# Causal attention of the first stage: bf16 parts and a loop over sequences against fp32 heads on masked, transposed tiles and a hand-ordered pipeline over sequences

## The chip, the core and the metric

The kernel runs on one core of one Trainium2 chip. The metric is the device time of one launch in microseconds. Before the change it is 8197.84 us, the median of 3 runs (8193.8 to 8207.55). One launch is a whole small network: eight stages follow one another, each closed by a barrier of all engines, and the change lies in the first of them.

## The reference

An input of 8 sequences of 512 tokens with 128 features goes through four blocks of a token mixer and a feed-forward part. The part that the change touches is causal attention with 16 heads of 8 features (`AH`, `AD`), on a layer-normed copy of the input:

```
q = layernorm_over_8(x @ Wq.T split into 16 heads) * qln_w + qln_b      (and k in the same way, with kln)
v = x @ Wv.T
p = softmax over k <= q of (q . k / sqrt(8))         512 x 512 scores of each of 16 heads and 8 sequences
x_out = x + (p @ v, heads side by side) @ Wu.T
```

All of it is fp32. Everything after this stage (local attention layers, a state space convolution, experts, banded attention, more experts, a memory and a last feed-forward part) is left alone by the change.

## The kernel before

`causal_attention` (from line 294) has a setup block and a main block. In the main block five engines run at the same time: GpSimd builds the convolution kernels of a later stage (`build_kernels`, lines 118 to 162), SyncE loads and stores for that, and TensorE, ScalarE and VectorE do the attention in a hardware loop over the 8 sequences. The block ends when the slowest of the engines has ended.

One turn of the loop is one sequence, and its steps follow one another. The sequence is turned by TensorE (L360), projected to k, q and v (L364), and VectorE takes mean and variance of each head of 8 features, the reciprocal root with a Newton step, gain and bias (L484 to L513). Then each fp32 number is written as three bf16 parts (h, m, l): VectorE splits (L518 to L527), ScalarE copies parts (L462), so that a head becomes 48 bf16 columns, whose product over 48 rows gives the fp32 score. TensorE turns these columns (`turn`, L376), ScalarE and VectorE copy the result to SBUF (L466, L531, L532).

After that the scores of the 16 heads are made twice. The first time queries lie on the partitions: `L393` makes a block of scores and `L394` adds the causal mask by a product with an identity; VectorE reduces each of four pieces of a head to its maximum (L541). Two halves of PSUM (`1536 * (h % 2)`) take turns, so TensorE is one head ahead. The maxima are split in bf16 parts as well, join the query columns and are turned again (L544 to L550, L376). The second time keys lie on the partitions (`st`, L410 and L411), the maximum is already subtracted by the three added rows, ScalarE takes the exponential (L472), and `av` multiplies with V in fp32 (L422), where a column of ones in `Vp` gives the sum of a row. The four groups of heads lie in four strips of 32 PSUM partitions. At the end the result is turned back (L434), divided (L557, L559), turned (L438) and projected (L442), and L562 adds it to `X`.

Waits are semaphore counts in the loop variable, and TensorE takes up sequence b + 1 only behind its last product of sequence b.

Two other stages serve as yardsticks later. The local attention (lines from 760) makes fp32 products on strips of the array: in L815 and L782 the weights are 32 columns wide and four products side by side go to four strips of columns, and L803 uses 64 rows by 32 columns. The banded attention (`def scores`, L1478 and L1482) makes scores of a head group from 32 rows and 128 columns, four row groups in turn, in the form that the change takes over:

```
for g in range(4):
    m = nc.tensor.matmul(psS[:, g, i * NK:(i + 1) * NK], qb[32 * g:32 * g + 32, ...], kT[32 * g:32 * g + 32, ...], start=False, ..., tile_position=(32 * g, 0))
```

## Time and profile before

| | |
|---|---|
| median of 3 runs | 8197.84 us (8193.8 to 8207.55) |
| profiled execution: its time / its span | 8198.14 us / 8196.3 us |
| mean granted clock of TensorE over the span | 0.833 of 2.4 GHz |
| attention block in it | first load of ScalarE at 50.3 us, last addition to `X` ends at 1323.8 us |
| next block's first instruction | 1324.7 us |
| GpSimd's work in the block | ends with the store of the kernels issued at 324.3 us |

The page gives the busy time of each engine and, in 40 slices, the clock that TensorE was granted. 1.00 is 2.4 GHz and 0.50 is 1.2 GHz; a number between is a mean over stretches at either. A busy TensorE means that matmuls were in flight, not that the array was full. An fp32 product is executed as two matmul instructions, each here called a pass: the 32 products of one call of the banded `scores` stand in the trace as 64. A pass by the trace lasts until its result is out, so of a batch of passes the distance to the start of the next batch is the throughput and the length of the last one its tail.

### The profile page before, as it was taken

How to read it: one execution, taken by the hardware profiler on the slowest of the kernel's cores; microseconds unless marked ns; L12 is line 12 of the kernel's file. 1: busy time of each engine (PE TensorE's matmuls, PEld its weight loads, DVE VectorE, ACT ScalarE, POOL GpSimd, SP SyncE). 2: the span in 40 equal slices, each digit the busy share in tenths (PEclk: the TensorE clock that was granted, in tenths of full speed). 3: DMA queues.
4: the chain of work that ended last, by engine and by line, in shares of the span. 5: the costliest groups of instructions: out<-in, count | busy, mean ns of one | idle time of the engine just before them, and what ended most of it. 6: DMA issues, size and time to landing. Idle time of an engine off the chain costs nothing. (4 is left out here: it accounts for less than half of the span.)

```text
span 8196.3 us, 165027 instructions
## 1 busy us (share of the span) xinstructions
PE 6489.1 (79%) x67387; PEld 3658.0 (45%) x67387; DVE 4962.8 (61%) x7815; ACT 2659.9 (32%) x3814; POOL 2737.7 (33%) x1501
## 2 busy tenths in 40 slices
PE   4878877997997997997997996969996789835533
PEld 1333333554554554554554554845554544413422
DVE  5343343995995995995995993024345444454566
ACT  1222222553553553553553551024442221111111
POOL 6400002773773773773773770000000022200000
PEclk7767867999999999999998996569997799855555
DMA  0000000000000000000000002200000000000000
GB/s 13 2 0 0 0 0 23 10 8 22 10 8 21 10 9 21 10 9 21 10 9 21 10 9 77 102 25 0 0 0 4 20 0 0 0 7 0 3 0 10
DMA packets 164618, 103.56 MB, mean 13 GB/s; under 512 B 120547, under 2 KB 142834, under 8 KB 162866
## 3 DMA queue, kind: packets, MB, share of 16 engines
q1 hardware_dynamic: 164050, 94.96, 4.0%
q8 instruction: 482, 7.90, 0.4%
q14 instruction: 86, 0.70, 0.0%
HBM read 66.82 MB, written 2.42 MB: 8 GB/s over the span
## 5 line engine op out<-in xcount | busy, mean ns | idle before, releaser
L1026 POOL TENSOR_TENSOR Lrn<-Lss,Lmhalf 128x16 f32<-128x16 f32 x384 | 1119.2, 2915 | 539.4 <-DVE Lss L942 539.4
L782 PE MATMUL LpsT<-Luw,LxsT 128*32 128x512 f32 x6144 | 836.4, 606 | 58.7 <-issue 34.9
L1032 POOL TENSOR_TENSOR Lra<-Lra,Lrn 128x1024 f32<-128x1024 f32 x384 | 730.6, 1903 | 45.5 <-POOL Lrn L1026 30.4
L873 ACT ACTIVATE LU<-LpsT 128x512 f32<-128x512 f32 x768 | 456.4, 594 | 562.6 <-PE LpsT L782 562.5
L938 DVE TENSOR_REDUCE Lss<-Lsq 128x16 f32<-128x1024 f32 x384 | 466.2, 1214 | 158.8 <-ACT Lsq L869 155.3
L960 DVE TENSOR_TENSOR Lra<-Lra,Lrb 128x1024 f32<-128x1024 f32 x384 | 468.2, 1219 | 6.5
L1044 POOL TENSOR_TENSOR Lpr<-Lpr,Lrden 128x1024 f32<-128x1024 f32 x192 | 365.1, 1902 | 287.6 <-DVE Lrden L1004 287.6
L770 PE MATMUL LpsK<-Lwqk,LxsT 128*128 128x512 f32 x768 | 396.7, 641 | 48.9 <-ACT LkT L890 38.4
L815 PE MATMUL LpsO<-LU,LPT 128*32 128x128 f32 x12288 | 403.0, 275 | 30.7 <-DVE LPT L982 27.1
L803 PE MATMUL LpsU<-LkT,LqT 64*32 64x64 f32 x24576 | 426.3, 219 | 0.0
L1372 DVE SCALAR_TENSOR_TENSOR Ehg<-EpsUG,Egb,Eus 102x512 f32<-102x512 f32 x256 | 192.1, 750 | 385.6 <-ACT Eus L1307 358.7
L815 PEld LDWEIGHTS LpsO<-LU,LPT 128*32 128x32 f32 x12288 | 355.5, 111 | 156.8 <-issue 121.8
L1790 POOL TENSOR_TENSOR Cus<-Cus,Cgl 128x512 f32<-128x512 f32 x128 | 162.1, 1266 | 773.3 <-DVE Cus L1855 773.3
L770 PE MATMUL LpsQ<-Lwqk,LxsT 128*128 128x512 f32 x768 | 390.4, 632 | 36.1 <-ACT LqT L878 15.5
L803 PEld LDWEIGHTS LpsU<-LkT,LqT 64*32 64x32 f32 x24576 | 384.8, 109 | 63.0 <-issue 46.5
L643 POOL MEMSET Lmhalf<- 128x32 f32 x1 | 0.1, 124 | 1000.5 <-POOLq L24 1000.5
L554 DVE COPY AOT<-ApsB 128x512 f32<-128x512 f32 x32 | 22.1, 691 | 502.5 <-PE ApsB L422 502.5
L422 PE MATMUL ApsB<-APT,AVp 128*32 128x512 f32 (+3 forms) x1024 | 308.8, 453 | 0.0
L869 ACT ACTIVATE Lsq<-LpsK 128x1024 f32<-128x1024 f32 x192 | 196.7, 1024 | 304.0 <-PE LpsK L770 304.0
L770 PEld LDWEIGHTS LpsK<-Lwqk,LxsT 128*128 128x128 f32 x768 | 137.4, 198 | 327.9 <-ACT LkT L890 207.8
L472 ACT ACTIVATE APT<-ApsA 128x512 f32<-128x512 f32 (+1 forms) x384 | 174.3, 527 | 332.3 <-PE ApsA L411 332.3
L541 DVE TENSOR_REDUCE Anm<-ApsA 128x1 f32<-128x128 f32 (+3 forms) x512 | 215.4, 483 | 106.0 <-PE ApsA L394 106.0
(542 smaller groups left out, 13446.7 us busy)
## 6 DMA issues: line engine op xcount, KB each, us to landing
Rtoep<-Kernels SPq DMA_DIRECT2D x8, 4096.0 KB, 12.9
Lwqk<-L_ffn_Wqkv SPq DMA_DIRECT2D x7, 1024.0 KB, 5.0
Lxs<-XF SPq DMA_DIRECT2D x50, 128.0 KB
Lxs<-XF SPq DMA_DIRECT2D x50, 127.0 KB
LxsA<-LXA SPq DMA_DIRECT2D x48, 128.0 KB
LxsA<-LXA SPq DMA_DIRECT2D x48, 127.0 KB
LPT<-L_ffn_Wqkv SPq DMA_DIRECT2D x7, 512.0 KB, 5.8
Lpr<-L_ffn_Wo SPq DMA_DIRECT2D x7, 512.0 KB, 6.4
```

The source lines that it names most:

```text
L422: m = nc.tensor.matmul(psB[r:r + 32, (g % 2) * 512 + kj * P:(g % 2) * 512 + 512], Vp[:, kj, h, :], PT[:, h % 2, o:o + n], start=(kj == 0), ...
L541: m = nc.vector.tensor_reduce(nm[:, qi, h:h + 1], psA[:, o:o + n], AX.X, ALU.max, negate=True)
L770: m = nc.tensor.matmul(psX[:, n * 512:(n + 1) * 512], xsT[:, par, j, :], wqk[:, c0:c0 + 512], start=True, stop=True)
L782: m = nc.tensor.matmul(psT[32 * q:32 * q + 32, :], xsT[:, par, j, 32 * n:32 * n + 32], uw[:, q, :, :], start=True, stop=True, tile_positio ...
L803: m = nc.tensor.matmul(psU[32 * q:32 * q + 32, o:o + 64], qT[r:r + 64, hp, 32 * wd:32 * wd + 32], kT[r:r + 64, hp, 32 * wd:32 * wd + 64], ...
L815: m = nc.tensor.matmul(psO[32 * wd:32 * wd + 32, 0:D], PT[:, j % 2, o:o + 32], U[:, t, u, g * D:(g + 1) * D], start=(g == 0 and half == 1) ...
L873: nc.scalar.activation(U[:, j, n, :], psT[:], ACT.Copy).then_inc(S["u_copied"], 1)
L938: nc.vector.tensor_reduce(ss[:, 16 * s:16 * s + 16], sq[:, s * 1024:(s + 1) * 1024].rearrange("p (h d) -> p h d", d=LD), AX.X, ALU.add).th ...
L960: nc.vector.tensor_tensor(ra[:, s], ra[:, s], rb[:, s], ALU.add).then_inc(S[add], 1)
L1026: nc.gpsimd.tensor_tensor(rn[:, 16 * s:16 * s + 16], ss[:, 16 * s:16 * s + 16], mhalf[:, 16 * s:16 * s + 16], ALU.pow).then_inc(S["rn_read ...
L1032: nc.gpsimd.tensor_tensor(A, A, bcast(rn[:, 16 * s:16 * s + 16], 2, LD), ALU.mult).then_inc(S[nrm], 1)
L1044: nc.gpsimd.tensor_tensor(pr[:, j % 2], pr[:, j % 2], bcast(rden[:], 2, 64), ALU.mult).then_inc(S["p_ready"], 1)
```

## The change

The stage is written anew. Nothing is split into bf16 parts: scores are products of fp32 heads. `Wq` and `Wk` are centred once on TensorE (`centre_weights`), so that the mean over 8 features drops out; projections come out with features on the partitions, and the variance of each head is a product of the squares with `c_mean`. `heads` (ScalarE) writes, for each j of four, a copy of the normalised queries and keys in which only every fourth head is kept (`own` is the mask) and the others are zero, plus a bias; 32 partitions then hold one head of the four masked ones, and one free partition row takes the maximum against a row of ones.

Scores of two heads at a time go to `psS` (two banks), scores of four heads at a time to `psP` (four banks), V products to `psO` (one bank) and everything else takes turns in one bank `psM`; `order` numbers its uses, and a use waits until the one before has been read. The mask is put into a bank first, by a product with start set, and the score products add to it. In `mix` only the first product of a bank has its start flag set; the others add or, where nothing was written yet, write.

The loop over sequences is written out in the program, as 11 iterations of 12 steps, and an iteration holds four sequences at once: `new` (projection and norm), `now` (scores for the maximum), `old` (scores for the exponential, V) and `out` (division, projection out). GpSimd's work, and all other stages, stay as they are. The setup block loads 14 arrays in place of 10 and clears `nmp` and `V`.

```diff
--- before.py
+++ after.py
...
+        xT = sb("xT", [P, 512]); qc = sb("qc", [P, 2, 512]); sq = sb("sq", [P, 2, 512]); qn = sb("qn", [P, 2, 512])
+        vr = sb("vr", [P, 2, 4, AH]); sd = sb("sd", [P, 2, 4, AH]); nt = sb("nt", [P, 2, 4, AH]); rx = sb("rx", [P, 2, 4, P])
+        qm = sb("qm", [P, 3, 4, 512]); km = sb("km", [P, 3, 4, 512]); V = sb("V", [P, 3, 4, AH, 32])
+        nA = sb("nA", [P, 4, 4, 4]); nO = sb("nO", [P, 4, 4, 3]); nmp = sb("nmp", [P, 4, 4, P])
+        PT = sb("PT", [P, 2, 4, 512]); OT = sb("OT", [P, 2, 4, 512])
+        rd = sb("rd", [P, 4, 4]); on = sb("on", [P, 4, P]); oT = sb("oT", [P, 512])
+        psS = ps("psS", [P, 2, 512]); psP = ps("psP", [P, 4, 512]); psO = ps("psO", [P, 512]); psM = ps("psM", [P, 512])
...
+        order = {("w", 0): 0}
+        for it in range(-1, B + 2):
+            for what, b in (("nm0", it - 1), ("x", it + 1), ("q", it + 1), ("k", it + 1), ("nm1", it - 1), ("v", it + 1), ("var", it + 1), ("nm2", it - 1), ("o0", it - 2),
+                            ("rq", it + 1), ("rk", it + 1), ("nm3", it - 1), ("o1", it - 2), ("o2", it - 2), ("o3", it - 2), ("ot", it - 2), ("y", it - 2)):
+                if has(b):
+                    order[(what, b)] = len(order)
...
+                nc.vector.memset(nmp[:], 0.0)
+                nc.vector.memset(V[:], 0.0).then_inc(S["zeroed"], 1)
+                v.wait_ge(S["zeroed"], 1)
+                nc.vector.memset(V[:, :, :, :, AD:AD + 1], 1.0)
...
-                with pe.Fori(0, B) as b:
-                    pe.wait_ge(S["xb_ready"], b + 1)
...
+                def misc(what, b):
+                    if order[(what, b)] > 0:
+                        pe.wait_ge(S["m_free"], order[(what, b)])
...
+                def turn_max(b, j):
+                    misc("nm%d" % j, b)
+                    pe.wait_ge(S["nm_ready"], b + 1)
+                    for qi in range(4):
+                        m = nc.tensor.transpose(psM[:, qi * P:(qi + 1) * P], nmp[:, qi, j, :], ident[:])
+                    m.then_inc(S["m_full"], 1)
...
+                def blocks(n):
+                    return ((tuple((q, q, 128 * q, 128) for q in range(4)), ((3, 0, 0, 384), (1, 0, 384, 128)), ((2, 0, 0, 256),))[n])
+                def scores(b, n):
+                    j, a, kind = n // 6, n // 3 % 2, n % 3
+                    if 24 * b + n > 0:
+                        pe.wait_ge(S["s_taken"], 24 * b + n)
+                    if n == 0:
+                        pe.wait_ge(S["qm_ready"], b + 1)
+                        pe.wait_ge(S["km_ready"], b + 1)
+                    if kind == 0:
+                        for u in range(2):
+                            nc.tensor.matmul(psS[:, u, :].rearrange("p (q k) -> p q k", q=4), identb[:], bcast(tri[:, 0, :], 1, 4), start=True, stop=True)
+                    for qi, k0, o, m in blocks(kind):
+                        for u in range(2):
+                            r = slice(64 * a + 32 * u, 64 * a + 32 * u + 32)
+                            last = nc.tensor.matmul(psS[:, u, o:o + m], qm[r, b % 3, j, qi * P:(qi + 1) * P], km[r, b % 3, j, k0 * P:k0 * P + m],
+                                                    start=(kind > 0), stop=True, skip_group_check=True, tile_position=(64 * a + 32 * u, 0))
+                    last.then_inc(S["s_ready"], 1)
+                def turned_blocks(n):
+                    return ((tuple((k, 128 * k, 128 * k, 128) for k in range(4)), ((0, 128, 0, 384), (2, 384, 384, 128)), ((1, 256, 0, 256),))[n])
+                def turned_scores(b, n):
+                    j, kind = n // 3, n % 3
+                    if 12 * b + n > 0:
+                        pe.wait_ge(S["exp_done"], 12 * b + n)
+                    if kind == 0:
+                        pe.wait_ge(*taken("nm%d" % j, b))
                         for g in range(4):
+                            nc.tensor.matmul(psP[:, g, :].rearrange("p (q k) -> p q k", q=4), identb[:], bcast(tri[:, 1, :], 1, 4), start=True, stop=True)
+                    for kj, q0, o, m in turned_blocks(kind):
+                        for g in range(4):
+                            r = slice(32 * g, 32 * g + 32)
+                            last = nc.tensor.matmul(psP[:, g, o:o + m], km[r, b % 3, j, kj * P:(kj + 1) * P], qm[r, b % 3, j, q0:q0 + m],
+                                                    start=(kind > 0), stop=True, skip_group_check=True, tile_position=(32 * g, 0))
+                    last.then_inc(S["st_ready"], 1)
+                def mix(b, n):
+                    j, kind = n // 3, n % 3
+                    pe.wait_ge(S["exp_done"], 12 * b + n + 1)
+                    if n == 0:
+                        pe.wait_ge(*taken("v", b))
+                    if kind == 0 and 4 * b + j > 0:
+                        pe.wait_ge(S["o_kept"], 4 * b + j)
+                    for kj, q0, o, m in turned_blocks(kind):
+                        for g in range(4):
+                            last = nc.tensor.matmul(psO[32 * g:32 * g + 32, q0:q0 + m], V[:, b % 3, kj, 4 * g + j, :], PT[:, n % 2, g, o:o + m],
+                                                    start=(kind == 0 and kj == 0), stop=True, skip_group_check=True, tile_position=(0, 32 * g))
+                    last.then_inc(S["av_done"], 1)
...
+                for it in range(-1, B + 2):
+                    new, now, old, out = it + 1, it, it - 1, it - 2
+                    for t in range(12):
+                        if has(old) and t == 0:
+                            turn_max(old, 0)
+                        if has(now):
+                            scores(now, 2 * t)
+                        if has(old):
+                            turned_scores(old, t)
+                        if has(now):
+                            scores(now, 2 * t + 1)
+                        if has(old) and t > 0:
+                            mix(old, t - 1)
+                        if has(new):
+                            if t == 0:
+                                turn_x(new)
+                            if t == 1:
+                                project(new, 0)
+                            if t == 2:
+                                project(new, 1)
+                        if has(old) and t == 2:
+                            turn_max(old, 1)
+                        if has(new):
+                            if t == 3:
+                                project_v(new)
+                            if t == 4:
+                                variance(new)
+                        if has(old) and t == 5:
+                            turn_max(old, 2)
+                        if has(out) and t == 5:
+                            turn_back(out, 0)
+                        if has(new):
+                            if t == 6:
+                                spread(new, 0)
+                            if t == 7:
+                                spread(new, 1)
+                        if has(old) and t == 8:
+                            turn_max(old, 3)
+                        if has(out):
+                            if t in (8, 9, 10):
+                                turn_back(out, t - 7)
+                            if t == 10:
+                                turn_out(out)
+                            if t == 11:
+                                project_out(out)
+                    if has(old):
+                        mix(old, 11)
...
+                def heads(b, k, ready):
+                    act.wait_ge(*taken(("rq", "rk")[k], b))
+                    if b >= 3:
+                        act.wait_ge(S["st_ready"], 12 * (b - 2))
+                    for j in range(4):
+                        m = nc.scalar.activation((qm, km)[k][:, b % 3, j, :], qn[:, k, :], ACT.Identity, bias=(qbias, kbias)[k][:, j:j + 1], scale=own[:, j:j + 1])
+                    m.then_inc(S[ready], 1)
+                def exponential(b, n):
+                    act.wait_ge(S["st_ready"], 12 * b + n + 1)
+                    if 12 * b + n >= 2:
+                        act.wait_ge(S["av_done"], 12 * b + n - 1)
+                    cols = (512, 512, 256)[n % 3]
+                    nc.scalar.activation(PT[:, n % 2, :, 0:cols], psP[:, :, 0:cols], ACT.Exp).then_inc(S["exp_done"], 1)
...
+                def maxima(b, n):
+                    j, a, kind = n // 6, n // 3 % 2, n % 3
+                    g = slice(2 * a, 2 * a + 2)
+                    v.wait_ge(S["s_ready"], 24 * b + n + 1)
+                    if kind == 0:
+                        m = nc.vector.tensor_reduce(nA[:, j, g, :], psS[:].rearrange("p u (q k) -> p u q k", q=4), AX.X, ALU.max, negate=True)
+                    if kind == 1:
+                        nc.vector.tensor_reduce(nO[:, j, g, 2], psS[:, :, 0:384], AX.X, ALU.max, negate=True)
+                        m = nc.vector.tensor_reduce(nO[:, j, g, 0], psS[:, :, 384:512], AX.X, ALU.max, negate=True)
+                    if kind == 2:
+                        m = nc.vector.tensor_reduce(nO[:, j, g, 1], psS[:, :, 0:256], AX.X, ALU.max, negate=True)
+                    m.then_inc(S["s_taken"], 1)
+                def add_max(b, j):
+                    full("nm%d" % j, b)
+                    nc.vector.tensor_tensor(qm[:, b % 3, j, :], psM[:], qm[:, b % 3, j, :], ALU.add).then_inc(S["m_free"], 1)
+                def newton(b):
+                    vf, sf, nf = (t[:].rearrange("p a j h -> p (a j h)") for t in (vr, sd, nt))
+                    v.wait_ge(S["sd_ready"], b + 1)
+                    nc.vector.reciprocal(sf, sf).then_inc(S["newton"], 1)
+                    v.wait_ge(S["newton"], 4 * b + 1)
+                    nc.vector.tensor_tensor(nf, sf, sf, ALU.mult).then_inc(S["newton"], 1)
+                    v.wait_ge(S["newton"], 4 * b + 2)
+                    nc.vector.tensor_tensor(nf, nf, vf, ALU.mult).then_inc(S["newton"], 1)
+                    v.wait_ge(S["newton"], 4 * b + 3)
+                    nc.vector.tensor_scalar(nf, nf, -0.5, 1.5, ALU.mult, ALU.add).then_inc(S["newton"], 1)
+                    v.wait_ge(S["newton"], 4 * b + 4)
+                    nc.vector.tensor_tensor(rx[:].rearrange("p a j (h d) -> p (a j h) d", d=AD), bcast(sf, 2, AD), bcast(nf, 2, AD), ALU.mult).then_inc(S["rstd_ready"], 1)
...
+                    for t in range(12):
+                        if has(old) and t == 0:
+                            add_max(old, 0)
+                        if has(now):
+                            maxima(now, 2 * t)
+                            maxima(now, 2 * t + 1)
+                        if has(old) and t == 2:
+                            add_max(old, 1)
+                        if has(new) and t == 4:
+                            inverse(new)
+                        if has(old) and t == 5:
+                            add_max(old, 2)
+                        if has(out) and t == 5:
+                            divide(out, 0)
+                        if has(new):
+                            if t == 5:
+                                newton(new)
+                            if t == 6:
+                                normalise(new, 0)
+                            if t == 7:
+                                normalise(new, 1)
+                        if has(old) and t == 8:
+                            add_max(old, 3)
+                        if has(out):
+                            if t in (8, 9, 10):
+                                divide(out, t - 7)
+                            if t == 11:
+                                add(out)
+                    if has(now):
+                        join_maxima(now)
...
+    own = (a[:, None] // AD % 4 == j).astype(np.float32)
+    one = (a[:, None] % 32 == AD * (3 - j)).astype(np.float32)
```

## Rows read from the trace of the kernel before

**Rows 1.** The page, busy time of each engine.
```profile
PE 6489.1 (79%) x67387; PEld 3658.0 (45%) x67387; DVE 4962.8 (61%) x7815; ACT 2659.9 (32%) x3814; POOL 2737.7 (33%) x1501
```
**Rows 2.** Line L562: count, duration min/median/max in ns, first and last start in us.
```profile
L562 DVE TENSOR_TENSOR X<-ApsB,X x8: 690/692/692, 247.3 to 1323.1; 128x512 f32 x8
```
**Rows 3.** Stretches of one sequence: length, busy PE, PEld, DVE, ACT, POOL; clock, DMA.
```profile
556.00:580.00 24.00, 6.86 (x29) 4.84 (x30) 15.03 (x25) 8.43 (x13) 0.00 (x0) 0.65 0.00 0
591.00:630.00 39.00, 38.47 (x128) 13.25 (x128) 25.68 (x63) 0.00 (x0) 0.00 (x0) 0.50 0.00 0
640.00:700.00 60.00, 60.00 (x237) 23.37 (x236) 2.07 (x3) 20.43 (x45) 0.00 (x0) 0.93 0.00 0
```
**Rows 4.** Timeline of TensorE, banded attention: start us, length us, line, count.
```profile
6320.15 0.81 PE L1478 MATMUL NpsS<-Nband,Nidentb 128*128 128x384 bf16 x4
6320.90 2.00 PE L1482 MATMUL NpsS<-NkT,Nqb 32*128 32x48 f32 x64
6322.83 1.13 PE L1452 MATMUL NpsX<-NxT,Nwqkv 128*128 128x512 f32 x2
...
6329.28 3.67 PE L1482 MATMUL NpsS<-NkT,Nqb 32*128 32x48 f32 x64
```
**Rows 5.** Stretches as in rows 3, of local and banded attention and this stage.
```profile
3040.00:3060.00 20.00, 19.48 (x412) 11.36 (x401) 19.93 (x23) 9.28 (x13) 16.08 (x8) 1.00 0.01 3
6320.00:6325.00 5.00, 5.00 (x77) 3.25 (x75) 3.61 (x4) 1.61 (x3) 0.00 (x0) 1.00 0.01 3
6330.00:6335.00 5.00, 5.00 (x89) 4.27 (x87) 3.04 (x3) 0.00 (x0) 0.00 (x0) 0.50 0.00 0
6240.00:6450.00 210.00, 176.71 (x3471) 131.63 (x3471) 121.75 (x67) 67.93 (x97) 0.00 (x0) 0.78 0.01 2
248.00:1324.00 1076.00, 857.18 (x3640) 378.29 (x3640) 384.13 (x735) 261.22 (x453) 64.34 (x76) 0.73 0.00 0
```
**Rows 6.** Timeline of TensorE as in rows 4, local attention at full clock.
```profile
3038.93 1.10 PE L803 MATMUL LpsU<-LkT,LqT 64*32 64x64 f32 x64
3039.84 0.40 PE L796 MATMUL LpsU<-Lmask,Lidentb 64*32 64x512 bf16 x4
3040.06 1.07 PE L803 MATMUL LpsU<-LkT,LqT 64*32 64x64 f32 x64
3041.06 1.06 PE L782 MATMUL LpsT<-Luw,LxsT 128*32 128x512 f32 x8
3041.95 1.93 PE L815 MATMUL LpsO<-LU,LPT 128*32 128x128 f32 x64
3043.69 1.04 PE L782 MATMUL LpsT<-Luw,LxsT 128*32 128x512 f32 x8
3044.67 1.09 PE L776 MATMUL LpsQ<-ident,Lra 128*128 128x128 f32 x8
3045.69 1.07 PE L782 MATMUL LpsT<-Luw,LxsT 128*32 128x512 f32 x8
```
**Rows 7.** Timeline of VectorE and ScalarE: start us, length us, line, idle before and releaser.
```profile
563.09 1.22 DVE L484 TENSOR_REDUCE As<-ApsA 128x128 f32<-128x1024 f32 x1 [2.94 <-PE ApsA L364]
569.06 0.95 DVE L495 RECIPROCAL Asd<-Asd 128x128 f32<-128x128 f32 x1 [0.63 <-ACT Asd L455]
571.29 1.23 DVE L505 TENSOR_TENSOR Acen<-Acen,Asd 128x1024 f32<-128x1024 f32 x1
593.70 1.68 DVE L541 TENSOR_REDUCE Anm<-ApsA 128x1 f32<-128x128 f32 x4 [2.56 <-PE ApsA L394]
581.02 1.88 ACT L466 ACTIVATE AkT<-ApsA 128x2048 bf16<-128x2048 f32 x1 [2.05 <-PE ApsA L376]
...
6323.99 2.42 ACT L1569 ACTIVATE Nqb<-NpsX,Nown 128x512 f32<-128x512 f32 x4 [3.04 <-PE NpsX L1452]
```
**Rows 8.** Timeline of VectorE, L509 beside GpSimd's products and later without.
```profile
74.73 10.97 DVE L509 TENSOR_TENSOR Acen<-Acen,Ahw 128x512 f32<-128x512 f32 x1
...
572.55 0.69 DVE L509 TENSOR_TENSOR Acen<-Acen,Ahw 128x512 f32<-128x512 f32 x1
```

More of the change, by code:

```diff
@@ L345, in causal_attention @@
+                v.wait_ge(S["scaled"], 1)
+                nc.vector.tensor_scalar(qbias[:], own[:], lnp[:, 1:2], None, ALU.mult)
+                nc.vector.scalar_tensor_tensor(out=kbias[:], in0=own[:], scalar=lnp[:, 3:4], in1=one[:], op0=ALU.mult, op1=ALU.add)
         with nc.Block() as block:
@@ new lines, in turn_out, with project_out @@
+                def turn_out(b):
+                    misc("ot", b)
+                    for qi in range(4):
+                        m = nc.tensor.transpose(psM[:, qi * P:(qi + 1) * P], on[:, qi, :], ident[:])
+                    m.then_inc(S["m_full"], 1)
+                def project_out(b):
+                    misc("y", b)
+                    for j in range(4):
+                        m = nc.tensor.matmul(psM[:, j * P:(j + 1) * P], oT[:, j * P:(j + 1) * P], wu[:], start=True, stop=True)
+                    m.then_inc(S["m_full"], 1)
@@ new lines, in keep_out @@
+                def keep_out(b):
+                    full("ot", b)
+                    nc.scalar.activation(oT[:], psM[:], ACT.Copy).then_inc(S["m_free"], 1)
+                keep_weights()
+                for it in range(-1, B + 2):
+                    new, now, old, out = it + 1, it, it - 1, it - 2
+                    for t in range(12):
+                        if has(old):
+                            exponential(old, t)
+                            if t > 0 and t % 3 == 0:
+                                keep_o(old, t // 3 - 1)
+                        if has(new):
+                            if t == 0:
+                                keep_x(new)
+                            if t == 1:
+                                keep_qk(new, 0)
+                            if t == 2:
+                                keep_qk(new, 1)
+                            if t == 3:
+                                keep_v(new)
+                            if t == 5:
+                                deviation(new)
+                            if t == 7:
+                                heads(new, 0, "qm_ready")
+                            if t == 8:
+                                heads(new, 1, "km_ready")
+                        if has(out) and t == 10:
+                            keep_out(out)
+                    if has(old):
+                        keep_o(old, 3)
```

347 lines of the change are left out of this document (129 added, 218 removed).

## The prediction

> **What bounds the kernel now.** I read the page first. No engine fills the span (TensorE is busy for 79% of it [rows 1]), so the stage decides, not the share. The change lies in one block, which the line of its last addition measures: L562 ends its eighth time at 1323.1 + 0.7 = 1323.8 us, and the seven turns after the first take (1323.1 - 247.3) / 7 = 153.7 us each [rows 2]. From the first load at 50.3 us the block is thus 1273.5 us long, of which the first turn (197 us, beside GpSimd's big products) is the longest. GpSimd is done with its part at 324 us, so attention alone sets the end of the block, and each microsecond that it loses or gains passes to the whole, since a barrier follows.
>
> The stretches of one turn show why it is long [rows 3]. For 24 us (norm, splitting) TensorE is busy for 6.9 us only; for 39 us it makes the scores for the maximum, busy throughout, at a granted clock of 0.50; for 60 us it makes the second scores and the product with V, busy throughout, at 0.93. The rest, some 30 us, are turns and copies one behind the other. So a turn is a serial sum in which TensorE has two thirds. The new kernel has to be priced as a TensorE stream with waits in it.
>
> **Prices at the full clock.** A pass over 32 rows and 128 weight columns stands in the banded attention: 64 passes from 6320.90 to 6322.83, 0.030 us each or 0.121 per round of four row groups [rows 4], at clock 1.00 [rows 5]; at 0.50 the same batch lasts 3.67 [rows 4, 5]. Four strips of columns: 64 passes of 128 columns take 1.74 us, 0.109 a round; 8 passes of 512 columns 0.98 us, 0.49 a round; unpacked 128-column passes 1.02 / 8 = 0.128 each, all at 1.00 [rows 5, 6]. The new scores have 32 rows and 128 to 384 columns, which no row shows: I take the larger of the two bounds, 0.125 a round for 128 columns (between 0.121 and 0.128), and by columns from the 0.49 for more (0.37 at 384, 0.25 at 256). A mask product of 512 bf16 columns: four of 384 columns take 0.75, so 0.25 each [rows 4].
>
> **TensorE for one sequence, full clock.**
> - `scores`: eight groups of 2 mask products (0.50), 16 passes of 128 columns in rounds of two (1.00), then 2 x 0.37 + 2 x 0.125 = 0.99, then 2 x 0.25: 2.98, in all 23.8 us.
> - `turned_scores`: four groups of 4 mask products (1.00), 8 rounds of four (1.00), 0.99, 0.50: 3.49, in all 14.0.
> - `mix`: 8 x 0.109 + 2 x 0.37 + 2 x 0.109 + 0.50 = 2.33, four times: 9.3.
> - Small work: 40 transposes (5.1), 16 products of 128 columns in two passes (4.1), two of 512 (2.0), 16 passes for the variance (1.9): 13.1.
> - Changes between unpacked, row and column strips, about 40: the row shows 0.91 from L803 to L796 in the same form and 1.00 from L803 to L782 in another, so 0.09 each [rows 6]: 3.6. The Trainium skill, TensorEngine Tiling (Array Packing), Key Properties, says that a change of tiling mode drains the engine. A drain would be the tail of a batch, 1.10 - 0.91 = 0.19 us [rows 6], and the sum 7.6 us; the row has half of that, and I use the row.
>
> Sum: 63.8 us, and about 127 at the half clock.
>
> **The other engines for one sequence.** VectorE: a reduction of 1024 elements is 1.22 us and four in a row save 0.09 each on 1.68 for 1280 [rows 7]; 512 elements are 0.69 [rows 2]. The three maxima of a group are 1.22 + 1.30 + 0.69 = 3.2, eight groups 25.7. Beside them: four `add_max`, two `normalise` and one `add` at 0.69, `newton` from the reciprocal's start to the wide product's end 3.5 (569.06 to 572.52 [rows 7]), four `divide` about 0.6, joining about 0.5: 11.2 in all, 37 of VectorE. ScalarE: an exponential over 2048 elements at the 1.88 of a copy of that size [rows 7], so 1.88 + 1.88 + 1.05 per j, 19.3; `heads` 2 x 2.42 [rows 7]; some 10 for copies and two table loads: 34. Neither can set a period above 64.
>
> **Where TensorE still waits.** `psS` is single: the next `scores` waits for the maxima of this one. Written out for three steps at the full clock (a hand-over costs the tail of 0.19 and about 0.1): after a large score batch (1.5) the maximum needs 0.3 + 1.22, and `turned_scores` (2.0) hides it; after the pair 0.5 and 1.5 the hidden work is 0.99, then `mix` and small work of about 2; the gaps that are left come to 1.5 in three steps, 6 a sequence. Then there are the places where a use of `psM` waits for a reader that is queued behind maxima: the second turn at t = 2, 5 and 8 (about 1 us each), `newton` at t = 5 with `add_max` and `divide` ahead of it (4.9 on VectorE against 3.5 of TensorE's queue, 2.5 with its waits), t = 10 (1), and the end of an iteration, where `add`, joining and `turn_max` follow one another (1.5). That is 8 more: 78 us an iteration at the full clock. At the half clock most gaps are covered by longer products: 130.
>
> **The clock.** It is the term I know least. The score stretch of before kept 0.50 over 39 us of busy TensorE; the stretch with fp32 products had 0.93 [rows 3]; the banded attention, the nearest in form and pace, was granted 0.78 over 210 us, all 1.00 in some five microseconds and 0.50 in others with TensorE busy in both [rows 5]. I take 0.8, which is 60% of the time at the upper level: 1 / (0.6 / 78 + 0.4 / 130) = 93 us an iteration.
>
> **The sum.** Iteration -1 holds one chain of projection, variance, Newton, spread and `heads`: the 24 us of before for that work [rows 3] plus the two `heads` and the variance, 35, and VectorE's operations with both sources in SBUF are held up beside GpSimd's products (10.97 against 0.69 [rows 8]; two such, 15 in part): 50. Iteration 0 has only `scores` and maxima, in turn: 46 at the half clock + 25.7 + 24 x 0.3 = 80. Iterations 1 to 6: 6 x 93 = 558. Iteration 7 lacks the projections: 84. Iteration 8 is `turned_scores` and exponentials in turn: 14 to 28 + 19.3 + 4, so 45. Iteration 9: 10. Together 827, and the setup is 2.5 longer (four more loads, a larger clear). 1273.5 - 829.5 = 444 us less. The profiled execution took 8198.1 us, 0.3 from the median of the runs, so I forecast **7755 us**. The written-out loop costs nothing in this sum: L803 puts 64 passes and as many weight loads through in 0.91 us [rows 6], and the new stage asks for some 1,600 such instructions in 78. The single start flag in `mix` changes no instruction count. All other stages keep their times.
>
> **Rivals.**
> - *The clock stays at the lower level*, as in the score stretch [rows 3]: 55 + 92 + 6 x 130 + 115 + 52 + 12 = 1106, 8033 us. For it: two of four row groups are used in `scores`, and 6330 to 6335 [rows 5] had 0.50 under row-group products. Against it: no iteration has 39 us of one kind. The Trainium skill, TensorE: Matmul & The Clock Gate, A second HAM failure mode: psum-queue depth-cycling, says that short idle spells between groups that cycle through PSUM make the clock swing; that would lie between this rival and the forecast, as in the banded rows.
> - *The upper level nearly always*, as in L815's stage [rows 5]: 45 + 70 + 6 x 78 + 70 + 40 + 8 = 701, 7628 us.
> - *The chain through `psS` sets the period*: nothing hides the maxima, 63.8 + 25.7 + 11.2 + 6 = 107 at the full clock, 125 at 0.8: 50 + 80 + 6 x 125 + 110 + 45 + 10 = 1045, 7972 us. Against it: TensorE has two other queues of work between the batches.
> - *Slower: the row groups run one after another.* Then the fp32 part of `scores` doubles (+19.8) and that of `turned_scores` quadruples (+29.9): 113 at the full clock with 14 of waits 127, 229 at half, 155 at 0.8: 50 + 100 + 6 x 155 + 145 + 90 + 10 = 1325, +51 and the setup: 8252 us. It loses from 147 us an iteration. Against it: 64 passes of 32 rows in 1.93 us [rows 4], where 0.128 each would be 8.2.
> - *The change does nothing to the period*, since another engine holds the block: GpSimd, done at 324 us, excludes it.
>
> **How the numbers follow.** Forecast 0.50 (own range 7660 to 7850), upper clock 0.20, lower clock 0.15, chain 0.10, serial row groups 0.03, something unseen 0.02. The range reaches below the upper-clock case, since its waits (14 us an iteration) may be smaller, and to the chain: 7570 to 7975. Less than 0.2% (16 us) can't be told from no change here; only the last two cases come near it: faster 0.95, same 0.01, slower 0.04.
>
> **What would show it.** In the new trace the additions to `X` are about 93 us apart; TensorE is busy for over 75% of the stage at 0.8; 32 passes of `turned_scores` over 128 columns take 1.0 us at full clock; the longest waits of TensorE are for VectorE at `psS`. I am wrong if TensorE is idle for more than a third of an iteration, if row-group rounds cost 0.2 us or more at clock 1.00, or if ScalarE ends the steps.

## The result and the profile after

The changed kernel takes 7640.26 us, the median of 4 runs (7618.69 to 7655.08), against 8195.82 before: a ratio of 0.9318 with a 95% interval of 0.9291 to 0.9344. The forecast was 7755 us and the range 7570 to 7975. The time lies in the range, but below the forecast's own 7660: the rival with the upper clock (7628) came nearest. (The forecast's own sum, 8198.1 - 444, is 7754.)

The profiled execution took 7618.69 us, the fastest of the four. The page's line of busy times, which answers to [rows 1]:

```profile
PE 6059.1 (80%) x69591; PEld 3581.0 (47%) x69599; DVE 4782.5 (63%) x7415; ACT 2631.8 (35%) x3566; POOL 2738.4 (36%) x1501
```

As before, the shares tell little; the stage does. The source line of the last addition, which answers to [rows 2] (instructions, shortest, median and longest in ns, first and last start in us):

```profile
L681 DVE TENSOR_TENSOR X<-ApsM,X x8: 691/692/692, 322.7 to 758.0; 128x512 f32<-128x512 f32 x8
```

The block begins at 51.3 us and ends at 758.0 + 0.7 = 758.7: 707 us in place of 1273.5, 566 less. From there to the end of the span it is 6858 us, before 6872 (8196.3 - 1323.8); among all the profiles below this rest is 6855 to 6873, the value of before among them, so it did not change. The median runs some 20 us above this one execution; the second profile, below, has a block of 730 us.

The windows of the changed kernel, cut where the maxima of a sequence are joined (L637), which is the end of each iteration: range, length, busy us of TensorE, its weight loads, VectorE, ScalarE and GpSimd with instruction counts, granted clock, DMA share, GB/s. They answer to [rows 3].

```profile
51.30:84.60 33.30, 16.54 (x53) 11.61 (x54) 8.43 (x8) 12.47 (x18) 29.07 (x7) 1.00 0.02 5
84.60:173.40 88.80, 62.75 (x288) 38.18 (x286) 37.03 (x41) 10.81 (x16) 80.48 (x50) 0.64 0.00 0
173.40:247.20 73.80, 64.65 (x752) 42.10 (x756) 33.72 (x48) 32.45 (x32) 52.02 (x131) 0.92 0.01 2
323.40:397.90 74.50, 64.39 (x796) 42.19 (x796) 35.99 (x57) 33.68 (x35) 1.90 (x4) 1.00 0.02 6
397.90:476.30 78.40, 69.53 (x796) 45.05 (x796) 35.99 (x58) 33.57 (x35) 0.00 (x0) 0.91 0.00 1
...
427.00:432.00 5.00, 4.04 (x46) 3.18 (x40) 2.15 (x4) 1.24 (x2) 0.00 (x0) 0.86 0.00 0
432.00:444.00 12.00, 11.21 (x82) 6.38 (x82) 5.96 (x10) 2.66 (x3) 0.00 (x0) 0.50 0.00 1
...
702.00:758.70 56.70, 38.77 (x536) 24.18 (x536) 8.76 (x24) 22.86 (x19) 0.00 (x0) 0.94 0.01 1
```

The reader is to see three things. A full iteration is 74.5 us at clock 1.00, with TensorE busy for 64.4: the forecast had 78 and 63.8. Iterations 4 to 6 take 78.4 to 78.5, each with a fall to 0.50 (1.2 GHz, where 1.00 is 2.4) of some 13 us, shown for iteration 4; TensorE's waits are those of iteration 3, but for the one for L623. And iteration 0 is the longest, at 88.8 us. The joins stand at 173.4, 247.2, 323.4, 397.9, 476.3, 554.7, 633.2 and 702.0.

The prices, in TensorE's timeline of iteration 3 (start, us, line, operation, buffers, tile, shape, count). They answer to [rows 4] and [rows 6]; the first line is from iteration -1.

```profile
54.96 2.04 PE L380 MATMUL ApsM<-AxT,Awc 128*128 128x512 f32 x2 [0.78 <-ACT AxT L541]
...
324.81 1.16 PE L446 MATMUL ApsS<-Akm,Aqm 32*128 32x128 f32 x16
325.90 1.04 PE L460 MATMUL ApsP<-Atri,Aidentb 128*128 128x512 bf16 x4
326.87 1.17 PE L464 MATMUL ApsP<-Aqm,Akm 32*128 32x128 f32 x32
327.87 1.03 PE L446 MATMUL ApsS<-Akm,Aqm 32*128 32x384 f32 x8
...
330.29 0.48 PE L446 MATMUL ApsS<-Akm,Aqm 32*128 32x256 f32 x2 [0.80 <-DVE AnO L626]
330.32 0.59 PE L464 MATMUL ApsP<-Aqm,Akm 32*128 32x384 f32 x2
...
333.41 1.08 PE L477 MATMUL ApsO<-APT,AV 128*32 128x128 f32 x32
334.43 1.13 PE L380 MATMUL ApsM<-AxT,Awc 128*128 128x512 f32 x2
```

From start to next start, 16 passes in two row groups take 1.09 us (forecast 1.00), four masks 0.97 (1.00), 32 passes in four row groups 1.00 (1.00), 8 passes of the longer blocks 0.96 (0.99), and the 32 passes of the mix 1.02 (0.87).

TensorE's waits in the same iteration (line waited at, releaser, us in all, times, longest):

```profile
PE ApsS L446 <- DVE AnO L626: 4.9, 6, 1.0
PE ApsM L415 <- DVE Aqm L641: 1.6, 2, 0.8
PE ApsS L446 <- DVE AnA L623: 1.2, 1, 1.2
PE ApsM L408 <- ACT Aqc L548: 1.2, 1, 1.2
PE ApsM L421 <- DVE Aon L677: 0.7, 1, 0.7
PE ApsM L408 <- DVE Anmp L637: 0.5, 1, 0.5
```

At `psS` TensorE waits 6.1 us (forecast 6), at `psM` 4.0 (forecast 8). The one wait of 1.2 for L623 stands behind `newton`, which the forecast priced at 2.5 among its 8; by its own entries it is 4.9 against 6 and 5.2 against 8.

### The profile page after: what moved, and what is told of

Read it like the earlier page. It is cut to its first block and busy times, and to the rows that moved or that the text cites. A ratio compares the mean times of both kernels' runs of the same rounds, so it can differ in the third digit from the quotient of the medians.

```text
span 7616.9 us, 168274 instructions
## 1 busy us (share of the span) xinstructions
PE 6059.1 (80%) x69591; PEld 3581.0 (47%) x69599; DVE 4782.5 (63%) x7415; ACT 2631.8 (35%) x3566; POOL 2738.4 (36%) x1501
## 5 line engine op out<-in xcount | busy, mean ns | idle before, releaser
L961 PEld LDWEIGHTS LpsU<-LkT,LqT 64*32 64x32 f32 x24576 | 384.3, 109 | 62.8 <-issue 46.3
L973 PE MATMUL LpsO<-LU,LPT 128*32 128x128 f32 x12288 | 381.1, 275 | 29.0 <-DVE LPT L1140 27.4
L1430 PE MATMUL EpsUG<-ExT,Eup 128*102 128x512 f32 x512 | 273.3, 616 | 7.7 <-DVE Ehg L1530 5.2
L928 PEld LDWEIGHTS LpsQ<-Lwqk,LxsT 128*128 128x128 f32 x768 | 133.0, 193 | 297.6 <-ACT LqT L1036 149.9
L1431 PE MATMUL EpsUG<-ExT,Egp 128*102 128x512 f32 x512 | 268.6, 607 | 0.0
L1109 DVE TENSOR_TENSOR Lra<-LpsK,Ltab 128x1024 f32<-128x1024 f32 x192 | 233.9, 1218 | 49.3 <-ACT Lsq L1027 49.3
```

The lines of the kernel that those rows point to most:

```text
L928: m = nc.tensor.matmul(psX[:, n * 512:(n + 1) * 512], xsT[:, par, j, :], wqk[:, c0:c0 + 512], start=True, stop=True)
L961: m = nc.tensor.matmul(psU[32 * q:32 * q + 32, o:o + 64], qT[r:r + 64, hp, 32 * wd:32 * wd + 32], kT[r:r + 64, hp, 32 * wd:32 * wd + 64], ...
L973: m = nc.tensor.matmul(psO[32 * wd:32 * wd + 32, 0:D], PT[:, j % 2, o:o + 32], U[:, t, u, g * D:(g + 1) * D], start=(g == 0 and half == 1) ...
L1430: nc.tensor.matmul(psUG[0:FQ, n % 2, 0, :], up[:, e, k * FQ:(k + 1) * FQ], xT[:], start=True, stop=True).then_inc(S["u_ready"], 1)
L1431: nc.tensor.matmul(psUG[0:FQ, n % 2, 1, :], gp[:, e, k * FQ:(k + 1) * FQ], xT[:], start=True, stop=True).then_inc(S["g_ready"], 1)
```

## The experiments

Theory A was that the gain is overlap: a stream of TensorE work priced by its passes, with the single `psS` as the wait that is left, and a clock that follows how well the stream is filled. Its rivals were that the new operations alone are cheaper, that row-group order or GpSimd sets the time, and that the clock goes its own way. Ratios are to the kernel before, with their intervals. Runs of the changed kernel itself stand first, since the profiled one was its fastest.

### The changed kernel again

> The changed kernel once more, as the yardstick for the three runs beside it. Both theories: 7640 us, within 20.

Measured 7647.82 us, 0.9329 (0.9314 to 0.9345): the same time. But the iterations differ: 76.4, 93.3, 78.7, 78.6, 78.6, 78.5, 68.7. Iteration 2 varies from execution to execution, 76.2 in the first profile and 93.3 here. VectorE's and GpSimd's timelines show what lies together in it, here and then in the first profile:

```profile
290.71 6.16 DVE L656 TENSOR_TENSOR Ant<-Asd 128x128 f32<-128x128 f32 x1
```

```profile
287.97 8.75 POOL L124 TENSOR_TENSOR Ktmp<-KCu,KBv 128x4096 f32<-128x4096 f32 x1 [0.23 <-POOL KCu L131]
```

```profile
287.94 0.31 DVE L656 TENSOR_TENSOR Ant<-Asd 128x128 f32<-128x128 f32 x1
```

```profile
288.88 9.87 POOL L124 TENSOR_TENSOR Ktmp<-KCu,KBv 128x4096 f32<-128x4096 f32 x1 [0.23 <-POOL KCu L131]
```

L656 is the first product of `newton`. In the first profile it ran just before GpSimd's large product began; here that product began first, L656 took 6.16 us in place of 0.31, and TensorE's longest wait at `psS` in iteration 2 is 14.2 us in place of 1.3.

### One sequence at a time

```
-        for it in range(-1, B + 2):
+        phases = [tuple(b if p == k else -1 for k in range(4)) for b in range(B) for p in range(4)]
+        for new, now, old, out in phases:
```

One sequence is in one role and the other roles are empty; the loops of the engines run over `phases` as well.

> The new operations, but one sequence at a time: each sequence goes through its four roles (new, now, old, out) before the next begins. Theory A (the gain is the overlap of four sequences; the new operations alone are no cheaper in a row than the old ones): a sequence takes the sum of the roles as the trace of the changed kernel shows them where they stand nearly alone, 33 (iteration -1) + 89 (iteration 0) + 48 (iteration 8) + 9 (iteration 9) = about 178 us, the stage 1424 us, the whole about 8340 us, slower than before. Theory B (the gain is in the cheaper fp32 operations themselves, pipelining adds little): about 100 us a sequence, the whole about 7720 us.

Measured 8234.51 us, 1.0048 (1.0032 to 1.0064): slower than before by 0.5%, and nearer to theory A. The windows of one sequence: its projection and norm, its scores for the maximum, its turned scores and mix, then the whole.

```profile
382.60:415.00 32.40, 18.50 (x68) 12.93 (x70) 6.00 (x9) 12.08 (x17) 0.00 (x0) 0.50 0.00 1
415.00:489.10 74.10, 47.24 (x222) 26.37 (x220) 24.52 (x33) 0.00 (x0) 0.00 (x0) 0.50 0.00 0
489.10:537.00 47.90, 33.70 (x482) 19.33 (x483) 3.00 (x6) 21.18 (x16) 0.00 (x0) 0.85 0.00 1
...
382.60:547.20 164.60, 105.48 (x796) 62.86 (x796) 36.41 (x55) 33.85 (x34) 0.00 (x0) 0.61 0.00 1
```

These are the same 796 instructions of TensorE as in iteration 3. In the pipeline they take 64.4 us and leave 10.1 idle; one after another they take 105.5 and leave 59.1 idle. Of the 90 us between them, 49 are waits and 41 the lower rate that came with the waits. The fp32 operations by themselves win nothing: the sequences are 163.9 us apart ((1366.5 - 219.0) / 7, the starts of this kernel's last additions), before 153.7 [rows 2]. The gain is the overlap. Whether the operations of before, interleaved in the same way, would gain as much, no run shows.

### Shorter reductions

```
-    ...rearrange("p u (q k) -> p u q k", q=4), AX.X
+    ...rearrange("p u (q k) -> p u q k", q=4)[:, :, :, 0:32], AX.X
```

The maxima read a quarter of the columns (in the other kinds as well); the rest is left out.

> Each maximum is taken over a quarter of its columns (part of the computation is left out). VectorE's reductions of a sequence fall from 25.7 to about 10 us. Theory A (TensorE's stream of products sets the period, VectorE at the score banks costs only the 6 us of waits that the trace shows): an iteration falls from 75 to about 69 us and iteration 0 by 16, together about -60 us, 7580 us. Theory B (the chain of scores and maxima through the two score banks sets the period): the whole 16 us of each iteration go, about -140 us, 7500 us.

Measured 7593.87 us, 0.9268 (0.9249 to 0.9286): nearer to theory A (7580) than to B (7500). Two iterations in its windows:

```profile
389.90:459.40 69.50, 64.44 (x796) 42.00 (x796) 20.05 (x57) 33.65 (x35) 0.00 (x0) 1.00 0.01 2
459.40:535.60 76.20, 71.67 (x796) 46.08 (x796) 19.96 (x56) 33.57 (x35) 0.00 (x0) 0.89 0.01 2
```

At clock 1.00 the iteration falls from 74.5 to 69.5 with TensorE's work unchanged: VectorE's reductions reach the period only through the wait at `psS`, worth 5 us. They are far from setting it: 16 us less of VectorE gave 5. In the next iteration the clock falls all the same (0.89), though TensorE's waits at `psS` are down to 0.6 us.

### The masks of the turned scores twice

```
+    nc.tensor.matmul(psP[:, g, :]..., identb[:], bcast(tri[:, 1, :], 1, 4), start=True, stop=True)
```

> The mask product of the turned scores is issued twice, 16 more products of 512 bf16 columns a sequence, 3.9 us of TensorE at the full clock. Theory A (TensorE's stream sets the period): +3.9 us in each of eight iterations, about +31 us, 7671 us. Theory B (TensorE has slack while VectorE takes maxima): within 8 us of the changed kernel.

Measured 7686.02 us, 0.9383 (0.9367 to 0.9398).

```profile
343.30:425.60 82.30, 73.47 (x812) 46.47 (x812) 35.96 (x57) 33.54 (x35) 0.00 (x0) 0.92 0.01 1
```

Sixteen more products, 4 us at 0.25 each, lengthen iterations 3 to 7 to 82 to 85 (75.2 for the last): by some 4 us and by further losses to the clock, and the total by 15 us more than theory A said. TensorE's stream sets the period; work added to it is not hidden.

### The row groups one behind the other

```
-    for kj, q0, o, m in turned_blocks(kind):
-        for g in range(4):
+    for g in range(4):
+        for kj, q0, o, m in turned_blocks(kind):
```

and the same in `scores`.

> The same score products, but all blocks of one row group before the next group. Theory A (four, or two, row groups run beside one another, and that makes the 32-row products affordable): the fp32 part of the scores doubles (+20 us an iteration) and that of the turned scores grows up to fourfold (+30), an iteration is about 120 us, the whole about 7980 us. Theory B (a 32-row product costs the same alone, the order does nothing): 7640 us as the changed kernel.

Measured 7761.71 us, 0.9472 (0.9453 to 0.9491), between the two expectations. Its timeline and the window of the iteration with the highest clock:

```profile
367.36 2.48 PE L464 MATMUL ApsP<-Aqm,Akm 32*128 32x128 f32 x29
...
374.28 1.71 PE L446 MATMUL ApsS<-Akm,Aqm 32*128 32x128 f32 x16
375.92 1.08 PE L477 MATMUL ApsO<-APT,AV 128*32 128x128 f32 x32
```

```profile
363.40:448.20 84.80, 75.92 (x796) 53.91 (x796) 35.93 (x57) 33.41 (x35) 0.00 (x0) 0.98 0.01 1
```

The short passes take 1.64 us in place of 1.09 (375.92 - 374.28), and 32 passes over 2.2 in place of 1.00; the longer blocks keep their times. So the row groups do run beside each other when the group changes with every product, and lose part of that when it does not: 10 us an iteration at nearly the same clock. Fully serial groups would have cost 50 by the forecast's sum (19.8 + 29.9).

### A start flag on every block

```
-    start=(kind == 0 and kj == 0), stop=True
+    start=(kind == 0), stop=True
```

With a start on every block the product with `V` no longer adds up to the reference's.

> The start flag of the product with V is set on each of the four diagonal blocks of a bank in place of the first alone; the count of instructions and all waits stay. Theory A (a flag costs nothing): as the changed kernel beside it, within 0.2%. Theory B (a start on a bank that is being written makes TensorE wait for the block before it, some 0.1 us for 12 more starts in each of four heads' groups): +5 us an iteration, about +40 us.

Measured 7646.4 us, 0.933 (0.9315 to 0.9346): the changed kernel's time. The flag changes what is computed and not the time.

### Filler in the first iteration

```
+    def fill(b):
+        if b == 0:
+            for g in range(2):
+                nc.tensor.matmul(psP[:, g, 0:2 * P], wu[:], wn[...], start=True, stop=True)
```

called behind each `scores`.

> Two needless fp32 products of 256 columns behind every score batch of the first sequence, into the banks that the turned scores will only use an iteration later; nothing else changes. In the changed kernel iteration 0 lasts 89 us, most of it at a granted clock of 0.50 with TensorE idle for a third. Theory A (the clock is what makes iteration 0 long, and it fell because TensorE had too little to do there): the clock is near 1.00, the iteration takes about 64 us, -25 us in all. Theory B (the waits on VectorE set iteration 0 whatever the clock): no gain, or up to +15 us for the added products.

Measured 7630.88 us, 0.9311 (0.9296 to 0.9327): not to be told from the changed kernel. Iteration 0, and two of the 24 calls:

```profile
84.60:168.10 83.50, 71.42 (x383) 47.75 (x382) 38.63 (x41) 10.82 (x16) 76.83 (x41) 0.90 0.00 1
```

```profile
86.83 2.08 PE L484 MATMUL ApsP<-Awn,Awu 128*128 128x256 f32 x4
...
109.73 1.13 PE L484 MATMUL ApsP<-Awn,Awu 128*128 128x256 f32 x4
```

The clock of this row is 0.90 and was 0.64, but both read 1.00 up to the first event of the clock's record, a rise at some 103 us here and 106 in the changed kernel; by the durations before it (2.08 us of a call that later takes 1.13) TensorE ran at the lower level until then. Counted so, the filler lifts the clock from about 0.52 to about 0.79. It costs about 30 us itself (some 1.0 us a call to the next instruction, 1.9 to 2.0 in six of them), while TensorE's own work fell from 62.8 to 42.7 us and its idle time from 26 to 12; some 5 us are left of it. Filling raises the rate and eats most of what it raises.

### Filler, and padding behind the variance

> Beside the filler products of iteration 0, eight more 256-column products stand behind the variance of every sequence (two passes of 256 columns each by two; worked out as two instructions at 0.56 us each from the 256-column product at the upper level, so about 1.1 us an iteration more work). Theory A: the lower clock of iterations 4 to 6 (granted 0.91, the fall starting right behind the variance) comes from TensorE's low streaming there; with it filled the iterations fall from 78.4 to about 75.5 us and the total by some 12 to 20 us against the filler alone (7631), to about 7615. Theory B: the fall comes from the waits of the next steps, as moving the mix suggests, and not from the variance; then the padding costs its 1.1 us eight times, to about 7640.

Two dummy products of 256 columns stand behind the variance of each sequence. Measured 7625.58 us, 0.9303 (0.9289 to 0.9317), again not to be told from the filler alone.

```profile
319.30:400.70 81.40, 71.33 (x800) 45.53 (x800) 35.93 (x57) 33.14 (x34) 4.23 (x5) 0.92 0.02 5
400.70:476.10 75.40, 65.35 (x800) 42.81 (x800) 35.91 (x56) 33.61 (x35) 0.00 (x0) 1.00 0.01 1
```

Iterations 4 to 6, 78.4 to 78.6 in both profiles of the changed kernel, fall to 75.4, 77.0 and 76.9, as theory A had it, but not the total with them (theory A 7615): iteration 3 has a fall instead (0.92). It differs between executions of the changed kernel as well (74.5 and 78.7), so one profile does not tell whether the padding put it there. In iterations 4 to 6 the padding made the falls shorter; it did not remove them.

### The mix ahead of the second scores

```
+    early = has(now) and t % 3 == 2
+    if has(old) and early:
+        mix(old, t - 1)
     if has(now):
         scores(now, 2 * t + 1)
-    if has(old) and t > 0:
+    if has(old) and t > 0 and not early:
```

> In every third step the product with V goes ahead of the second score batch, where TensorE waits 0.96 us for VectorE to empty the score banks. Theory A (the period is TensorE's stream plus the waits that nothing covers): this wait goes four times an iteration, -3.8 us in each of seven iterations, about -27 us against the changed kernel beside it. Theory B (the chain through the score banks sets the period, so work put ahead of a batch delays it): no gain or up to +15 us.

Measured 7595.22 us, 0.927 (0.9254 to 0.9285), below the changed kernel's interval and faster than both kernels. The window of iteration 5, and TensorE's wait that changed (in iteration 3 of the changed kernel 4.9, 6 times):

```profile
465.00:535.50 70.50, 64.22 (x796) 42.19 (x796) 35.75 (x57) 33.64 (x35) 0.00 (x0) 1.00 0.01 2
```

```profile
PE ApsS L446 <- DVE AnO L629: 1.0, 2, 0.8
```

The iterations are 72.7, 74.3, 72.6, 72.0, 70.5, 72.0 and 63.8. The wait gave 4 us, from 74.5 to 70.5, both at clock 1.00. The rest is the clock, 0.97 over 175 to 700 us where the second profile of the changed kernel has 0.91.

### The mix ahead of the scores in every step

> The mix of the old group goes ahead of the second scores in every step, not in every third. Theory A: what was gained is that TensorE has work while the scores wait for the reductions of the batch before, and this holds in every step: no slower than every third step, 7580 to 7600. Theory B: outside every third step the score bank is free in time, and a mix put first only delays the scores and so the reductions behind them: 2 to 4 us an iteration are given back, 7610 to 7630.

Measured 7670.77 us, 0.9359 (0.9345 to 0.9373): slower than every third step, and more so than theory B had it.

```profile
341.70:418.30 76.60, 68.85 (x796) 44.32 (x796) 35.52 (x56) 33.39 (x34) 0.00 (x0) 0.94 0.01 1
418.30:500.70 82.40, 75.59 (x800) 47.81 (x796) 35.69 (x58) 33.54 (x34) 0.00 (x0) 0.85 0.01 1
...
580.40:653.20 72.80, 64.91 (x796) 42.37 (x796) 35.51 (x56) 33.47 (x35) 0.00 (x0) 1.00 0.01 2
```

At clock 1.00 it takes 72.8, better than the changed kernel and 2.3 worse than every third step, as theory B had it for the wait. What made it slow is the clock: 0.83 to 0.94 in the other iterations.

### All three together

> Filler in iteration 0, padded variance and the mix ahead of the second scores in every third step, together. Theory A (three separate gains): 7595 of the mix alone, less 16 of the filler as it stood against the changed kernel, to about 7580. Theory B (the mix has already taken the clock's falls away, and the filler only trades idle time for its own work): 7595 to 7610, no better than the mix alone.

Measured 7597.14 us, 0.9259 (0.9245 to 0.9272): theory B. Its interval overlaps that of the mix alone, so filler and padding add nothing that can be told.

### Without GpSimd's products

```
-    with g.Fori(0, 5) as i:
-        ... (all products that build the filter of the later stage)
```

> GpSimd's products that build the filter for the later stage are left out, so that the filter is not computed; all else is as in the changed kernel. Theory A: iterations 0 and 2 are long because VectorE's operations on SBUF wait while GpSimd runs its 4096-element products beside them (10.97 us against 0.69 for the same reduction in the kernel before); without them iteration 0 falls from 89 to the 75 to 80 us of the others at most, iteration 2 stays at 74 to 78 in every run, and the attention ends 10 to 30 us earlier. Theory B: iteration 0 is long by its lower clock alone (rows of half the rate up to 173 us); then it stays within 3 us of 89.

Measured 7624.84 us, 0.93 (0.9286 to 0.9314); the attention ends at 755.6 us, 781.7 in the second profile of the changed kernel and 758.7 in the first. Iteration 0 begins with the first score products, here at 80.4 us, in the changed kernel at 84.3 (third fence, with one of VectorE's lines in its iteration 0):

```profile
80.40:164.80 84.40, 64.78 (x288) 39.49 (x288) 30.41 (x41) 10.81 (x16) 0.00 (x0) 1.00 0.00 0
```

```profile
80.44 1.01 PE L422 MATMUL ApsS<-Atri,Aidentb 128*128 128x512 bf16 x2 [3.89 <-ACT Akm L545]
81.38 2.08 PE L426 MATMUL ApsS<-Akm,Aqm 32*128 32x128 f32 x16
```

```profile
84.27 1.01 PE L442 MATMUL ApsS<-Atri,Aidentb 128*128 128x512 bf16 x2 [3.90 <-ACT Akm L565]
...
127.09 4.15 DVE L656 TENSOR_TENSOR Ant<-Asd 128x128 f32<-128x128 f32 x1
```

From the first score products to the join, iteration 0 falls from 89.1 to 84.4, between the two expectations, and iteration -1 ends 3.8 us earlier. GpSimd's products thus cost 8.6 us up to the first join, in both iterations through `newton` on VectorE; the 10.97 us of the expectation are those of a product of before [rows 8], not of a reduction. Iteration 2 is 78.9 in this one profile, near its neighbours. The rest of iteration 0's length is its own chain of scores and maxima at the lower rate: its 16 passes last 2.08 us, in iteration 3 of the changed kernel 1.16, and the 1.00 in the row only means that no event of the clock is on record yet.

## Why the prediction came out as it did

**What held.** The block sets the time, and what it lost passed to the whole: the block ends 565 us earlier of the 579 between the two profiled executions; the other 14 lie within the spread of the rest. TensorE's price of a sequence (63.8, measured 64.4) came from rows of other stages with the same row and column groups; its waits at `psS` (6, measured 6.1, or 4.9 without the one behind `newton`) and the order of the two other engines (VectorE 37, measured 36.0; ScalarE 34, measured 33.7) came as written. An iteration at the upper level was forecast at 78 and is 74.5; the difference is TensorE's waits, 10.1 in place of 14. Of the signs that the prediction named, TensorE is busy for 580 of the block's 707 us, 32 passes take 1.00 us and the longest waits are at `psS`; only the distance of the additions, 74.5 to 78.5 us in place of 93, came out otherwise.

**What was mis-sized: the clock.** The step "I take 0.8 ... 93 us an iteration" failed. Over iterations 1 to 6 the windows show 0.91 to 1.00, and the mean iteration is (633.2 - 173.4) / 6 = 76.6 us. That is 6 x 16.4 = 98 of the 121 us by which the block came out shorter than forecast. Put into the forecast's own formula, the measured mean of 0.94 (88% of the time at the upper level) gives 82 us, so 11 of the 16 us are the clock, and the rest is mostly the shorter waits. The second profile of the changed kernel, slower than the median, has 80.7 us an iteration at a mean clock of 0.91, still 12 below the forecast. The banded attention was the wrong neighbour to read the clock from: the stage of L815, named in the upper-clock rival, was nearer [rows 5]. That rival's sum (701 us for the block; 707 in the first profile, 730 in the second) came nearest, in part by luck: it has 78 us an iteration with no fall of the clock, where an iteration without a fall takes 74.5 and one with it 78.5, so waits priced too long stand in for the falls.

**The other iterations.** Iteration -1 was priced at 50 and took 33.3, and 29 once GpSimd's products were gone: its chain, priced at 35, is 29 long, and its hold-up beside GpSimd, priced at 15, is 4. Iteration 0, at 80, took 88.8; its hold-up of some 5 us was not in the sum. So the forecast saw the hold-up, but too large and in one iteration alone. Iteration 7 was 68.8 in place of 84 (the clock again), the last two 56.7 in place of 55, the setup 1.0 in place of 2.5.

**The rivals.** The lower clock and the chain through `psS` (107 us an iteration at full clock) did not come; the run with short reductions shows that the whole wait for VectorE is worth 5 us. Serial row groups, the way to slower, are excluded by the prices and by the run that orders them so. The other way to slower was not in the forecast: without overlap the same operations lose to the kernel before.

**What stays open.** Why the clock falls where it does. The Trainium skill, TensorE: Matmul & The Clock Gate, A second HAM failure mode: psum-queue depth-cycling, puts such swings down to short idle spells between groups that cycle through PSUM; the fall in iteration 4 begins behind the variance's passes over 16 columns (L394), at a wait of 0.96 us at `psS`, and taking these waits away in every third step took most falls with it. But iteration 3 passes the same place with the same wait and without a fall:

```profile
352.77 1.96 PE L394 MATMUL ApsM<-Amean,Asq 128*128 128x16 f32 x16
357.18 0.70 PE L446 MATMUL ApsS<-Akm,Aqm 32*128 32x256 f32 x4 [0.96 <-DVE AnO L626]
...
427.24 1.96 PE L394 MATMUL ApsM<-Amean,Asq 128*128 128x16 f32 x16
431.65 1.22 PE L446 MATMUL ApsS<-Akm,Aqm 32*128 32x256 f32 x4 [0.96 <-DVE AnO L626]
```

And the runs with short reductions and with the mix first in every step have fewer or shorter waits and still have iterations at 0.83 to 0.89. The runs show that the falls change with the order of the stream; they don't show the rule.

## What to carry to other kernels

When stages of several sequences are interleaved, price the busiest engine's stream by its own rows, add the waits at the buffers that are single, and measure the clock, which here was higher in the interleaved stream: one after another the same products took 105 us of TensorE at 0.61, interleaved 64 at 1.00. Then look for the one wait that is left and put work that is already due ahead of it, only where it waits: that gave some 50 us more here, and the same move made everywhere lost 20 to 30, by the clock. Let the row group change with every short pass: 32 passes of 128 columns took 1.00 us so, and over 2.2 group after group; blocks of 256 and 384 columns lost nothing.

## What the runs showed of the hardware that was not expected

- The clock reads 1.00 where nothing is on record yet. In the window from 51.3 to 84.6 us it is 1.00, while two passes over 512 columns take 2.04 us at 54.96, and 1.13 in iteration 3; the first event of the record in this stage is a rise at 106 us. The Trainium skill, TensorE: Matmul & The Clock Gate, warns that the clock's trace events have been unreliable; here the duration of a known shape decides.
- Batches in different row groups overlap across instructions of two functions: at 330.32 passes of `turned_scores` start between two halves of a score batch whose own start had been held up.
- The first 128x128 product of `newton` on VectorE takes 4.15 and 6.16 us beside GpSimd's products of 2048 and 4096 elements, 0.29 to 0.31 without one beside it, and the wait spreads to TensorE through `psS` (7.8 us in iteration 0 and 14.2 in iteration 2 of the second profile, 1.3 at the same place in iteration 0 without those products). In iteration 2 the long wait came where GpSimd's product had begun first.
